# A graph layer on one core: 48 ungathered blocks in place of 43, tile sets cut loose from the units, another order of the start

### What does this kernel compute?

```python
h = jnp.maximum(layernorm(x), 0.0)
att = sigmoid(h[src] @ W_att[:128] + h[dst] @ W_att[128:] + b_att)
messages = (h[src] @ W_msg + b_msg) * att
agg = segment_sum(messages, dst, num_segments=12500)
gi = agg @ W_ih.T + b_ih;  gh = h @ W_hh.T + b_hh        # three parts of 128 each
r = sigmoid(i_r + h_r); z = sigmoid(i_z + h_z); n = tanh(i_n + r * h_n)
new = (1 - z) * n + z * h
out = x + gamma * (new - mean(new)) * rsqrt(var(new) + 1e-5) + beta   # over nodes
```

### Which lines change?

There are 48 dense blocks (6144 nodes), so the gathered part is 6356 nodes and 1600 tiles in place of 1760. The loop has 49 units of 40 steps; the first 48 hold 33 or 34 tiles each, the last one 10. Index and window data are still loaded in sets of 40 tiles, now counted by tiles and not by units, and the keys of a block are loaded apart from them. GRU steps of gathered nodes are 128 wide (50 in place of 88), placed by a list of jobs. In the first stage the search and weight data are loaded from ACT's queue; the coarse search data is loaded as one row and spread by a matmul; the search on DVE is placed at other chunks, its first step ahead of all, and the making of the keys behind all chunks; the destination scores are stored in two parts, the first ahead of the last chunks; ACT makes the first dense block's gates among the casts of the keys, and the first eight tile gates among them; all of `agg` but its first 1024 columns is zeroed within the first unit. At the end `x` and the output go with four consecutive rows per partition, and the stored dense results come back in two parts.

```diff
-UNITS = 44
-TILES_U = 40
+BLOCKS = 48
+UNITS = BLOCKS + 1
+STEPS_U = 40
+SET = 40
+SPARSE = 1600
+LAST_TILES = 10
-GRU_AT = (2, 14, 26)
-RZ_AT = (8, 20, 32)
+GRU_AT = (2, 10, 18, 26, 33)
+RZ_AT = (8, 16, 23, 32, 39)
...
-STEP = 80
+STEP = 128
+def first_tile(u):
+    return (SPARSE - LAST_TILES) * u // BLOCKS if u <= BLOCKS else SPARSE
+def tiles_before(u, s):
+    n = first_tile(u + 1) - first_tile(u)
+    return first_tile(u) + (min(s, n) if u == BLOCKS else s * n // STEPS_U)
+def gru_jobs(steps):
+    jobs, at, gathered = [], {}, 0
+    for u in range(UNITS):
+        for slot, s in enumerate(GRU_AT):
+            if slot in ((4,) if u == BLOCKS else (1, 3)):
+                continue
+            ready = sum(1 for j in range(gathered, steps) if groups_needed(j) <= groups_before(u, s))
+            if slot == 0 and u >= 2:
+                job = ("dense", u - 2)
+            elif slot and ready >= (2 if slot == 2 and u < BLOCKS else 1):
+                job = ("gather", gathered)
+                gathered += 1
...
 # POOL
-            def unit(p, par):
-                u = 2 * p + par
-                set_ready(pool, p, par)
-                for i in range(TILES_U):
-                    wait_reuse(pool, tiles_summed, u * TILES_U + (i + 1 - ROWS_RING))
-                    gather(par, i)
+            for t in range(SPARSE):
+                if t % SET == 0:
+                    set_ready(pool, t // SET)
+                wait_reuse(pool, tiles_summed, t + 1 - ROWS_RING)
+                nc.gpsimd.indirect_dma_start(
+                    row_ring[:, t % ROWS_RING, :], None, table,
+                    bass.IndirectOffsetOnAxis(ap=set_idx[:, t // SET % 2, t % SET:t % SET + 1], axis=0)
+                ).then_inc(gathered[t % ROWS_RING], 16)
 # ACT, the start of the loop
-            act.wait_ge(first_score, 16)
-            for h in range(HI):
-                last = dense_gate(0, h, 1)
-            last.then_inc(gates_dense, 1)
+            keep_edges(11)
+            act.wait_ge(score_loaded[0], 16)
+            act.wait_ge(sparse_stored, 32)
+            for h in range(HI):
+                if h == HI // 2:
+                    cast_lo(0)
+                    for e in range(12, 18):
+                        keep_edges(e)
+                if h == HI - 10:
+                    for i in range(2):
+                        act.wait_ge(h_stored[i], 16 * ((CHUNKS + 1 - i) // 2))
+                last = dense_gate(0, h)
+                if h >= HI - 6 * GATES_EARLY and (HI - 1 - h) % 6 == 0:
+                    gate(GATES_EARLY - 1 - (HI - 1 - h) // 6)
+            last.then_inc(gates_dense, 1)
+            cast_lo(1)
+            for e in range(18, 24):
+                keep_edges(e)
 # PE
+            for u in range(UNITS):
+                for s in range(STEPS_U):
+                    t = tile_at(u, s)
+                    if t is not None:
+                        scatter(t)
+                    if u < BLOCKS and s % PER_BEAT in (0, 2):
+                        build(u, 2 * (s // PER_BEAT) + (s % PER_BEAT) // 2)
...
+                    if u and PARTS_AT <= s < PARTS_AT + PARTS:
+                        for h in slices_of(s - PARTS_AT, HI):
+                            last = block_part(u - 1, h)
+                        last.then_inc(block_parts, 1)
+                    k = job_at(u, s, GRU_AT)
+                    if k is not None:
+                        gru(k)
 # DVE, first stage
             dve.wait_ge(consts_made, 10)
+            find_rows()
             for c in range(CHUNKS + 3):
...
-                if c in (6, 8):
-                    find_tiles((c - 6) // 2)
-                if c in (10, 12):
-                    find_firsts((c - 10) // 2)
-                if c == 18:
-                    make_keys(0)
-            make_keys(1)
...
-            link(nc.vector.memset(agg, 0.0))
+                if c in (7, 11):
+                    find_tiles((c - 7) // 4)
+                if c in (15, 18):
+                    find_firsts((c - 15) // 3)
...
+            make_keys(0)
+            make_keys(1)
 # SP, the end
-                sp.dma_start(out[c * CHUNK:(c + 1) * CHUNK, :].rearrange("(t p) d -> p t d", p=P),
+                sp.dma_start(out[c * CHUNK:(c + 1) * CHUNK, :].rearrange("(p t) d -> p t d", t=TPC),
```

More of the change, by code:

```diff
@@ L33, with tile_at, groups_before, groups_needed @@
 DENSE_AT = 8
-GRU_AT = (2, 14, 26)
-RZ_AT = (8, 20, 32)
-U_AT = (9, 21, 33)
-N_AT = (13, 25, 37)
-NEW_AT = (14, 26, 38)
+GROUP_LAG = 3
+GRU_AT = (2, 10, 18, 26, 33)
+RZ_AT = (8, 16, 23, 32, 39)
+U_AT = (10, 18, 25, 34, 40)
+N_AT = (13, 21, 28, 37, 43)
+NEW_AT = (15, 23, 30, 39, 45)
 ROWS_RING = 10
 GATES_RING = 8
-STEP = 80
+GATES_EARLY = 8
+ZEROED = 1024
+STEP = 128
 BOUNDED = "node ids: 0 to the number of nodes by their definition, then held at the first dense node"
+def first_tile(u):
[3 more added lines that the diff above has]
+    return first_tile(u) + (min(s, n) if u == BLOCKS else s * n // STEPS_U)
+def tile_at(u, s):
+    t = tiles_before(u, s)
+    return t if tiles_before(u, s + 1) > t else None
+def groups_before(u, s):
+    return GROUPS if u == BLOCKS and s > LAST_TILES + GROUP_LAG else max(0, tiles_before(u, s) - GROUP_LAG - 1) // GROUP
+def groups_needed(j):
+    return min(GROUPS, 16 * (j // 5) + (6, 9, 12, 15, 18)[j % 5])
+def gru_jobs(steps):
[10 more added lines that the diff above has]
+                gathered += 1
+            else:
+                continue
+            at[u, slot] = len(jobs)
+            jobs.append(job)
+    jobs.append(("dense", BLOCKS - 1))
+    jobs += [("gather", j) for j in range(gathered, steps)]
+    return jobs, at
 def slices_of(part, total):
@@ L134, in gnn_program @@
         agg = part(0, AGG_W)
-        a_buf = [part(A0_AT, A_W).rearrange("p (h d) -> p h d", d=P), part(A1_AT, A_W).rearrange("p (h d) -> p h d", d=P)]
+        LN_AT, KEY_AT = (A0_AT, A1_AT) if BLOCKS % 2 else (A1_AT, A0_AT)
+        a_buf = [part(at, A_W).rearrange("p (h d) -> p h d", d=P) for at in (LN_AT, KEY_AT)]
         m_all = part(M_AT, HI * WIDE).rearrange("p (h d) -> p h d", d=WIDE)
-        spot = [A1_AT]
+        spot = [LN_AT]
         def place(width, rows=P):
@@ L384, in group_bases, with set_ready, keys_ready, nodes_of @@
             return list(values)
[L386 to L395, removed]
-            u = 2 * p + par
[L398 to L405, removed]
+        def set_ready(engine, k):
+            engine.wait_ge(set_loaded[k % 2], 16 * (2 + GROUPS_S) * (k // 2 + 1))
+        def keys_ready(engine, b):
+            engine.wait_ge(keys_loaded[b % 2], 32 * (b // 2 + 1))
+        def nodes_of(k):
+            kind, i = JOBS[k]
+            return (D0 + i * P, P) if kind == "dense" else (i * STEP, min(STEP, D0 - i * STEP))
+        def entry_of(k):
+            kind, i = JOBS[k]
+            return i if kind == "dense" else BLOCKS + i
+        def new_at(k):
+            kind, i = JOBS[k]
+            at, w = nodes_of(k)
+            return h_blk[:, k % 2, :] if kind == "dense" and i < BLOCKS - 2 else part(at, w)
+        def job_at(u, s, steps):
+            for slot, step in enumerate(steps):
+                v = u - (step // STEPS_U)
+                if s == step % STEPS_U and (v, slot) in JOB_AT:
+                    return JOB_AT[v, slot]
+            return None
         def all_slow_tiles(eng, slow_tile):
@@ L460, in _ @@
[L460 to L467, removed]
@@ new lines, in load_h, with after_new @@
+            def load_h(k):
+                at, w = nodes_of(k)
+                sp.dma_start(h_blk[:, k % 2, 0:w], hT_dram[:, at:at + w]).then_inc(h_loaded[k % 2], 16)
+            def after_new(k):
+                kind, b = JOBS[k]
+                sp.wait_ge(new_done, k + 1)
+                if kind == "dense" and b < BLOCKS - 2:
+                    sp.dma_start(hn_dram[:, b * P:(b + 1) * P], h_blk[:, k % 2, :]).then_inc(new_stored, 16)
+                    sp.wait_ge(new_stored, 16 * (b + 1))
+                if k + 2 < len(JOBS):
+                    load_h(k + 2)
@@ L470, in _ @@
+            for c in range(4):
+                load_x(c)
             for c in range(CHUNKS + 3):
@@ L566, in _ @@
-            load_set(0, 0)
+                if c == 21:
+                    store_scores(0)
+                if c == 24:
+                    sp.wait_ge(scores_stored[0], 16)
+                    sp.wait_ge(sparse_stored, 32)
+                    sp.wait_ge(bases_made, 1)
+                    load_score(0)
+                    load_set(0)
+                    load_set(1)
+            store_scores(1)
+            store_dense(0)
+            sp.wait_ge(dense_stored[0], 32)
+            load_keys(0)
@@ L567, in _ @@
+            sp.wait_ge(scores_stored[1], 16)
+            load_score(1)
+            load_keys(1)
             for c in range(2):
                 sp.wait_ge(h_stored[c], 16 * ((CHUNKS + 1 - c) // 2))
[L569 to L579 removed]
@@ L580, in _ @@
-            unit(UNITS // 2 - 1, 0)
```

(202 more changed lines are left out.)

695 lines of the change are left out of this document (260 added, 435 removed).

### What does the profiler show before the change?

How to read it: one execution, slowest core, us unless ns; L and a number is a source line. 1 busy time by engine, 2 the same in 40 slices (tenths; PEclk the granted TensorE clock), 3 DMA queues, 4 the chain that set the end, 5 groups by cost and what they waited for, 6 DMA issues and landing times.

```text
span 2606.5 us, 51662 instructions
## 1 busy us (share of the span) xinstructions
PE 2145.4 (82%) x16757; PEld 2004.9 (77%) x16757; DVE 1904.4 (73%) x4599; ACT 1889.4 (72%) x6472; POOL 1903.5 (73%) x1864
## 2 busy tenths in 40 slices
PE   2436898898888889888888888889888888889985
PEld 2324888788888888788887888788887888888884
DVE  4766787777777777777777777777777777777744
ACT  1258787868887778778787788868877788878533
POOL 4736777777777777777777777777777777777770
PEclk8765899989998999889998999988999999989986
DMA  7742222222222222222222222232222222222246
GB/s 134 225 137 49 58 61 59 57 64 61 59 60 60 62 61 61 59 63 60 58 60 60 61 59 59 58 65 59 59 58 60 64 60 58 60 63 58 60 110 193
DMA packets 207015, 188.41 MB, mean 72 GB/s; under 512 B 105096, under 2 KB 172858, under 8 KB 206618
## 3 DMA queue, kind: packets, MB, share of 16 engines
q0 software_dynamic: 59136, 122.10, 20.8%
q1 hardware_dynamic: 147610, 63.01, 10.2%
HBM read 158.86 MB, written 26.10 MB: 71 GB/s over the span
## 4 chain that ended last, share of the span: by engine, by line
PE 27%; DMA 20%; POOL 17%; ACT 13%; DVE 12%; issue 9%; SPq 1%; DVEq 0%; ACTq 0%; POOLq 0%
DMA row_ring<-node_table,set_idx 19%; POOL row_ring L721 15%; PE ps L1379 14%; ACT big L836 8%; PE ps L1363 7%; ACT gate_ring L832 4%; PE ps L1374 3%; DVE big L1129 3%; DVE gate_ring L1112 2%; DVE key_hot L1084 2%; PE ps L1386 1%; PE ps L1385 1%; POOL big L702 1%; POOL big L716 1%; DVE n_blk L1142 1%
## 5 line engine op out<-in xcount | busy, mean ns | idle before, releaser
L721 POOL DMA_INDIRECT row_ring<-node_table,set_idx x1760 | 1808.8, 1028 | 583.0 <-issue 374.8
L836 ACT ACTIVATE big<-set_score,big 128x128 f32<-128x128 f32 x4214 | 1362.2, 389 | 4.3 <-DMA set_score<-dst_scores 4.3
L1379 PE MATMUL ps<-big 128*128 128x128 f32 x8428 | 1243.7, 285 | 0.0
L1379 PEld LDWEIGHTS ps<-big 128*128 128x128 f32 x8428 | 1071.5, 195 | 0.0
L1363 PE MATMUL ps<-gate_ring,row_ring 128*128 128x64 f32 x3520 | 732.4, 294 | 322.2 <-DVE gate_ring L1112 315.9
L832 ACT ACTIVATE gate_ring<-set_win,row_ring 128x64 f32<-128x64 f32 x1760 | 595.1, 342 | 542.7 <-DMA row_ring<-node_table,set_idx 510.7
L1363 PEld LDWEIGHTS ps<-gate_ring,row_ring 128*128 128x128 f32 x3520 | 586.8, 210 | 448.0 <-DVE gate_ring L1112 395.7
L1112 DVE SCALAR_TENSOR_TENSOR gate_ring<-lane,set_rel,gate_ring 128x64 f32<-128x64 f32 x1760 | 493.0, 281 | 581.6 <-ACT gate_ring L832 566.6
L1129 DVE TENSOR_TENSOR big<-ps,big 128x784 f32<-128x784 f32 x688 | 664.4, 966 | 0.0
L1374 PE MATMUL ps<-key_hot,lo_hot 128*128 128x196 bf16 x2752 | 386.3, 267 | 0.0
L1084 DVE TENSOR_TENSOR key_hot<-lane_key,set_key 128x1568 bf16<-128x1568 bf16 x344 | 332.1, 965 | 0.4
(11 more groups left out here) (116 smaller groups left out, 991.4 us busy)
## 6 DMA issues: line engine op xcount, KB each, us to landing
row_ring<-node_table,set_idx POOLq DMA_INDIRECT x1760
big<-in_x_dram SPq DMA_DIRECT2D x48, 256.0 KB, 6.9
node_table<-big SPq DMA_DIRECT2D x24, 258.0 KB
hT_spill<-big SPq DMA_DIRECT2D x24, 256.0 KB, 5.7
out_dram<-big SPq DMA_DIRECT2D x24, 256.0 KB
set_win<-dst_scores SPq DMA_DIRECT2D x176, 32.0 KB
h_blk<-hT_spill SPq DMA_DIRECT2D x87, 40.0 KB
set_score<-dst_scores SPq DMA_DIRECT2D x43, 64.0 KB, 2.9
```

Of the source, the lines that this page charges most:

```text
L721: nc.gpsimd.indirect_dma_start(row_ring[:, i % ROWS_RING, :], None, table, bass.IndirectOffsetOnAxis(ap=set_idx[:, par, i:i + 1], axis=0)) ...
L836: return nc.scalar.activation(a_buf[par][:, h, :], set_score[:, score, :], ACT.Sigmoid, bias=m_all[:, h, D:ROW])
L1379: return nc.tensor.matmul(ps[:, AM_BANK, 0:P], m_all[:, h, 0:D], a_buf[1 - par][:, h, :], start=h == 0, stop=h == HI - 1)
```

### What were the times without the change?

| what | before |
|---|---|
| median of 3 runs | 2605.41 us |
| profiled execution: its own time, its span | 2608.6 us, 2606.5 us |
| PE busy | 2145.4 us (82%), 16757 matmul records |
| DVE busy | 1904.4 us (73%) |
| ACT busy | 1889.4 us (72%) |
| POOL busy | 1903.5 us (73%), 1864 instructions |
| gathers of the table (L721) | 1760, 1808.8 us busy, 1028 ns each |

### What was predicted before the run?

The prediction took POOL's gathers to bound the loop before the change and PE to be tightest after. Loop, start and end savings gave 2605 - 78 - 35 - 7 = 2485 us, range 2415 to 2565.

### Did it help?

Run time went down by 9.2%.

The changed kernel takes 2367.64 us (median of 4 runs, 2366.19 to 2370.40) against 2607.23 us before (median of 4 runs); the ratio is 0.9079 with a 95% interval of 0.9061 to 0.9097. The profiled execution took 2366.6 us, its span 2364.5 us. That is 240 us less, where 120 us less was forecast.

A forecast was written before the change was run, and what follows sets the result against it.

The forecast's parts named there:

- The gathers bound the pace before: Loop before the change: POOL issued one gather per 1.336 us, so a unit of 40 took 53.5 us.
- The start gets 35 us shorter: Before the loop: gathers start beside the first block's gates and the search leaves the chunks' way, 35 us less.
- The end gets 7 us shorter: After the loop: loads spread better and larger output rows, about 7 us less of 126 us.
- A unit, the stretch of the loop that builds one dense block, falls from 53.5 to 47 us: Loop: 44 x 53.5 = 2354 us becomes 48 x 47 plus about 20 us, 2276 us: 78 us less.
- TensorE's own work: PE in a loop unit: 46.6 us before, 44.5 after losing 6.9 tiles and a third of a GRU step.
- The allowance for waits: Loop unit after the change: part of the waits goes, so 44.5 us of PE work becomes a 47 us unit.
- a third of a GRU step per unit: PE's work in a loop unit: a third of a GRU step is lost, while GRU steps get wider; not sized separately.
- GpSimd's own need after the change: POOL in a loop unit: 33.1 tiles x 1.248 us = 41.3 us, leaving PE the tightest engine.
- the strongest way to slower: Loop: PE's 6.8 us waits per unit are handshake and stay; unit 51.3 us, time 2691 us; chance of slower 0.10.

### Why it came out faster, and by twice the forecast

**The main cause is the move of work from gathered tiles to dense blocks.** In the kernel before, the indirect gathers of GpSimd (POOL) set the pace of the loop: with every second gather left out it took 2297.8 us (one run) instead of 2602.2. The change takes 160 of 1760 gathers away and adds five dense blocks to 43, work for TensorE (PE), VectorE (DVE) and ScalarE (ACT), which had room beside the gathers: in 600 to 2100 us they were busy for 88%, 76% and 79%. With 44 blocks and 1760 gathers, and all else as changed, the kernel took 2561.2 us; with 48 and 1600 it takes 2367.6. So 194 of the 240 us come from the numbers of blocks and gathers, and about 44 from all the rest, the 44th block among it. At 1.336 us each, 160 gathers are 214 us, and the loop fell by 203.

Point by point:

- *The gathers bound the pace before.* Right: halving them saved 304 us.
- *The start gets 35 us shorter, because gathers start beside the first gates and the search no longer holds up the chunks.* The size was right, the first reason was not: the first gather starts at 151.3 us in place of 187.6, but before the change ten gathers already ran beside these gates (from 187.6 us, with the gates from 180.7 to 209.4). What held them is that GpSimd stood idle for 36.6 us until window data, loaded from the stored destination scores, had landed; now the store of these scores starts at 109.3 us in place of 175.2, and that wait is gone. Which part of the reordering brings the scores forward was not tested.
- *The end gets 7 us shorter by loads that are spread better and larger output rows.* It got 2.3 us shorter. Before, about 15 us of the chain behind the last gather were SyncE's issue of DMAs, and after the change there are none; but the sum of the last block, at which the forecast put nothing, now stands largely behind the last tile, alone on TensorE. With half of the block sums left out this stretch was 11.9 us shorter. (The 126 us that the forecast took for the end hold 62 us of the loop.)
- *A unit, the stretch of the loop that builds one dense block, falls from 53.5 to 47 us, the loop by 78 us.* The direction was right, the size was not: a unit takes 44.4 us (1500 us / 1120 tiles x 33.1), the loop fell by 203 us. The missing 2.6 us in 48 units are 125 us; less some 5 us lost at the end, that is the miss of 117 us.

**The step that failed is TensorE's own work, put at 46.6 us per unit before and 44.5 after.** After the change TensorE is busy for 41.6 us per unit, and the whole unit, at 44.4 us, is no longer than the work alone was put. The allowance for waits, 2.5 us, came out near: TensorE is not busy for 1500 - 1407.7 = 92.3 us of 1500, 2.7 us per unit. No sum stood behind that allowance, so its fit is partly luck. The forecast took the busy time of a loop that waits for gathers as the work that would remain without the waits. It is not: the kernel before, with the same matmuls and half of its gathers, showed 43.3 us busy per unit over 1500 us, where it had shown 47.0 (46.6 in the 600 us that the forecast read). A matmul that stands alone shows its whole duration, one that follows close on another is partly hidden behind it: in the changed kernel a record of the block sums lasts 285 ns, but 6616 of them fill 964.1 us, 146 ns each. TensorE's busy time per record was 125 ns in the kernel before, 115 ns with half of its gathers, 119 ns in the changed kernel, and 142 ns in the changed kernel with half of the block sums left out. The granted clock was 0.91, 0.94, 0.92 and 0.90 in the same order, but between the first two, with the same matmuls, a record of the block sums lasted 284 and 283 ns, so the clock is not what moved.

The other terms of that sum weigh less. The forecast took off a third of a GRU step per unit, where the schedule takes off one step of three and widens the rest; with the steps 80 nodes wide again TensorE was busy for 41.9 us per unit in place of 41.6. GpSimd's own need after the change, put at 41.3 us per unit from 1.248 us per gather, was too low: it left out waits of 41.1 us in 600, none of them longer than 0.3 us, which are the ordinary gap between two gathers. A gather takes 1.336 us and a unit's gathers 44.3 us, so GpSimd stayed as tight as any engine.

The busy time of the weight loads was the better measure: 1238.8 / 28.1 = 44.1 us per unit before and 42.6 us with half of the gathers, a drop of 1.5 us where the matmuls' busy time dropped by 3.6. The Trainium skill, in "Perfetto Trace Analysis", section "Identifying the Most-Contended Engine", says that matmul busy share is no good measure of how close a kernel is to its roofline, because pipelined matmuls look smaller in the trace, and that the busy share of LDWEIGHTS is one to use instead. This case's traces agree as far as one amount of work goes: between these two runs a matmul record fell from 125 to 115 ns of busy time, a weight load from 117 to 113.

What the strongest way to slower assumed, that the 6.8 us of TensorE's waits per unit come from the handshake of gate, mask and matmul and stay whole, did not hold: its idle time ahead of the tiles' matmuls fell to 2.2 us per unit (73.5 of 1500 us). A part does come from the engines among themselves: with half of the gathers left out it stayed at 2.2 us in the changed kernel (73.1 of 1500 us), and in the kernel before it fell only to 3.3 us (106.9 of 1500 us).

The changed loop has two limits that lie almost on each other. One is the gathers' pace: GpSimd issues them with no gap over 0.3 us, 1.34 us each, 44.4 us per unit, and with half of the block sums left out on TensorE it still does so, at 1.335 us each, so that kernel (2342.1 us in place of 2367.6) gained only 8.7 of the 22.6 us of its span in the loop. The other is the work of the compute engines with their waits for each other: with half of the gathers left out the kernel took 2366.7 us, no less. Which of these engines binds there stays open; with gathered GRU steps 80 nodes wide again TensorE had more work and the kernel took 2369.9 us, the same within the intervals, so TensorE alone is not shown to, and the wider steps are not a cause of the gain that can be measured.

### What carries over to other kernels?

Where one engine's serial work sets a loop and others wait for it, move work to those others until the limits meet; here 160 gathers at 1.34 us each went away, 214 us, and with five more blocks the loop still fell by 203. Don't take an engine's busy time in a waiting loop as the work that stays when the waits go: for matmuls it is too high, so compare with a stretch where they follow close on each other, or with the weight loads. Look at the longest of an engine's waits before you take them for slack: GpSimd's, 41.1 us in 600 before and 28.7 after, were never longer than the 0.3 us between two gathers. So it had no slack: 1158.9 us busy and 342.2 us of such gaps make up 1500 us before, 1159.0 and 341.3 us after. A full engine is a limit, but not always the only one: leaving out half of the gathers helped before and not after.

### What did the runs show of the hardware that was not expected?

TensorE's busy time per matmul record ran from 115 to 142 ns within one family of kernels, at granted clocks of 0.90 to 0.94. With half of the block sums left out 27% fewer records gave only 13% less busy time, and that is not the mix alone: a record of the block sums went from 146 to 181 ns of busy time, one of the tiles' matmuls from 188 to 217. And the gathers held the same 1.34 us each (449 in 600 us) before and after, though taking half of them away helped only before; equal pace in two traces did not mean an equal gain from fewer gathers.
